# Attention loop rebuilt: 64-row score tiles, fused norms, routing two to four steps earlier

**Profile.** One profiled execution on the slowest core, in us unless ns is written; L12 is line 12 of the kernel. 1 busy time (PEld: TensorE's weight loads), 2 busy tenths in 40 slices (PEclk: granted clock), 3 DMA queues, 4 the chain that ended last, 5 costly groups with the idle time before them and its releaser, 6 DMA issues.

```text
span 398.2 us, 6255 instructions
## 1 busy us (share of the span) xinstructions
PE 322.0 (81%) x2097; PEld 259.2 (65%) x2097; DVE 243.9 (61%) x648; ACT 199.9 (50%) x381; POOL 217.1 (55%) x273
## 2 busy tenths in 40 slices
PE   0798398988889883330599999999999999999970
PEld 0665264555646562220389999899999999998870
DVE  7641436789999997760157655676665666666410
ACT  1354258766575530000266666566666566665700
POOL 5260601445456684577056258486575947665670
PEclk9997579999999995555589999999999999999995
DMA  6930290000021212441744455346444553100120
GB/s 200 356 101 2 95 339 16 28 26 28 1 81 41 69 54 78 142 157 45 227 142 121 158 147 173 116 136 191 134 159 122 173 165 101 48 20 2 46 68 13
DMA packets 34248, 43.00 MB, mean 108 GB/s; under 512 B 4354, under 2 KB 27600, under 8 KB 34088
## 3 DMA queue, kind: packets, MB, share of 16 engines
q1 hardware_dynamic: 28648, 32.84, 27.0%
q0 software_dynamic: 4608, 9.53, 7.2%
q10 hardware_dynamic: 960, 0.23, 0.3%
HBM read 30.71 MB, written 14.81 MB: 114 GB/s over the span
## 4 chain that ended last, share of the span: by engine, by line
PE 61%; issue 9%; ACT 8%; DVE 8%; POOL 6%; DMA 5%; SPq 1%; POOLq 0%; ACTq 0%; DVEq 0%
PE ps_s L1058 23%; PE ps_a L1075 10%; PE ps_f L1075 5%; PE ps_o L1075 5%; POOL slots L431 4%; ACT q_diag L493 4%; DMA x_all<-in_x_dram 3%; PE ps_s L892 2%; PE ps_x L969 2%; DVE row L732 2%; PE ps_x L1037 2%; PE ps_a L1089 1%; ACT oT_sb L541 1%; PE ps_a L942 1%; PE ps_a L945 1%
## 5 line engine op out<-in xcount | busy, mean ns | idle before, releaser
L827 DVE TENSOR_TENSOR w_lo<-w_raw,w_hi 128x512 fp32r<-128x512 f32 x56 | 43.1, 769 | 59.3 <-ACT w_hi L578 59.3
L572 ACT ACTIVATE g_f<-ps_s,b_cols 128x512 f32<-128x512 f32 x64 | 44.1, 689 | 62.5 <-PE ps_s L1058 62.3
L457 POOL DMA_INDIRECT acc<-out_dram,token x32 | 36.2, 1132 | 32.0 <-DMA out_dram<-res,token 21.6
L1058 PE MATMUL ps_s<-x_hi,w_hi 128*128 128x512 f32 x128 | 52.3, 409 | 0.7 <-DVE x_lo L791 0.7
L834 DVE TENSOR_TENSOR g_lo<-g_f,g_hi 128x512 fp32r<-128x512 f32 x64 | 49.2, 768 | 5.2 <-ACT g_hi L582 5.2
L1058 PE MATMUL ps_s<-x_hi,w_lo 128*128 128x512 f32 x128 | 51.4, 402 | 0.0
L1058 PE MATMUL ps_s<-x_lo,w_hi 128*128 128x512 f32 x128 | 51.4, 402 | 0.0
L467 POOL DMA_INDIRECT out_dram<-res,token x32 | 33.7, 1053 | 31.4 <-DVE res L818 24.3
L431 POOL DMA_INDIRECT slots<-row,slot_i x32 | 31.9, 998 | 21.3 <-DVE row L778 13.2
L582 ACT ACTIVATE g_hi<-g_f 128x512 fp32r<-128x512 f32 x64 | 39.8, 622 | 0.3
L578 ACT ACTIVATE w_hi<-w_raw 128x512 fp32r<-128x512 f32 x56 | 34.8, 621 | 0.0
(11 more groups left out here) (214 smaller groups left out, 785.8 us busy)
## 6 DMA issues: line engine op xcount, KB each, us to landing
w_raw<-in_L_ffn_W_dram SPq DMA_DIRECT2D x64, 256.0 KB, 3.0
slots<-pad_row SPq DMA_DIRECT2D x1, 4160.0 KB, 14.9
xg<-slots SPq DMA_DIRECT2D x7, 520.0 KB, 3.9
x_all<-in_x_dram SPq DMA_DIRECT2D x4, 512.0 KB, 9.4
c_all<-in_ctx_dram SPq DMA_DIRECT2D x4, 512.0 KB, 9.7
out_dram<-x_all SPq DMA_DIRECT2D x8, 256.0 KB, 2.1
b_b<-in_L_ffn_b_dram SPq DMA_DIRECT2D x1, 1024.0 KB, 6.9
xg<-slots SPq DMA_DIRECT2D x4, 130.0 KB, 2.2
```

The costliest lines, as they stand in the source:

```text
L457: nc.gpsimd.indirect_dma_start(acc[:, t, :], None, out_rows, bass.IndirectOffsetOnAxis(ap=token[:, e % 3, t:t + 1], axis=0), bounds_check= ...
L572: nc.scalar.activation(g_f[:, g % 3, :], ps_s[:, (g % 2) * CAP:(g % 2 + 1) * CAP], ACT.Gelu, bias=b1_cols[:, g:g + 1]).then_inc(gelu_done, 1)
L827: nc.vector.tensor_tensor(w_lo[(e + 1) % 2][:, j, :], w_raw[:, j, :], w_hi[(e + 1) % 2][:, j, :].bitcast(F32), ALU.subtract).then_inc(w_lo ...
L1058: last = mm(bank, a, b[:, s, k, :], start=(n == 0), stop=(n == 3 * KC - 1))
```

**Timings so far.**

| what | before |
|---|---|
| median of 3 runs | 400.72 us |
| the profiled execution, its time | 399.98 us |
| the profiled execution, its span | 398.2 us |
| VectorE busy, 130 to 140 us of the span | 9.44 of 10 us |
| TensorE busy, same stretch | 8.88 of 10 us |
| ScalarE busy, same stretch | 5.36 of 10 us |
| GpSimd busy, same stretch | 6.29 of 10 us |
| TensorE busy, 150 to 180 us | 9.84 of 30 us, granted clock 0.50 to 0.55 |
| TensorE busy, 200 to 398 us | 186.22 of 198 us, granted clock 0.97 |

**Computes.**

```python
def mlstm_cell(q, k, v):                     # q = layernorm(x), k = v = ctx; S = 256, D = 256, 8 heads of 32
    ig = (concat([q, k, v]) @ igate_w.T + igate_b).T
    fg = (concat([q, k, v]) @ fgate_w.T + fgate_b).T
    cs = cumsum(log_sigmoid(fg))
    log_D = tril(cs[:, :, None] - cs[:, None, :]) + ig[:, None, :]      # -inf above the diagonal
    m = max(log_D, -1)
    C = (einsum('hsd,htd->hst', qh, kh) / sqrt(32)) * exp(log_D - m)
    normalizer = maximum(abs(C.sum(-1)), exp(-m))
    h = einsum('hst,htd->hsd', C / (normalizer + 1e-6), vh)
    return layernorm(h.reshape(S, D)) * ln_scale

x = x + vmap(mlstm_cell)(layernorm(x), ctx, ctx)                        # 8 batches
xf = layernorm(x).reshape(2048, 256)
topv, topi = top_k(xf @ Wr + br, 2)                                     # 8 experts
# each expert takes its first 512 tokens; gates = softmax(topv)
# h = gelu(xg @ W1 + b1); out = h @ W2 + b2; x = x + scatter_add(gate * out)
```

**Patch.** Scores are computed on 64-row halves: `q_diag` holds two heads side by side instead of four, ScalarE fills it with two 128-row operations scaled by a 0-or-SCALE column instead of four 32-row copies, and each product reads 64 rows and 256 columns. The den chain loses one operation, the division is one operation over both tiles, `ln_scale` is applied on VectorE together with the mean, and the residual is added on VectorE with the reciprocal deviation; GpSimd loses both full-width operations. The normalised rows that are routed are written by ScalarE instead of VectorE, and the even tile's sums are copied by ScalarE. The lags fall: row turned 7 to 4, routed 7 to 5, ranked and placed 9 to 6, scattered 9 or 10 to 6. The loop has 21 steps instead of 25. The first expert's weight splits leave the loop for the stretch before it, all but the last three on VectorE. ScalarE's gelu table is loaded at the loop's end. The sums are turned back on TensorE as before.

```diff
         def batch_at(step, lag):
             b = (step - lag) // 2
             return b if (step - lag) % 2 == 0 and 0 <= b < NBATCH else None
+        def place(h):
+            k, j = divmod(h, HPC)
+            return ((j // 2) * 4 + k * 2 + j % 2) * P
...
+            def scatter(b, halves):
+                pool.wait_ge(placed, b + 1)
+                if b == 0:
...
+                    for k in range(2):
...
+                        nc.gpsimd.indirect_dma_start(
+                            slots, bass.IndirectOffsetOnAxis(ap=slot_i[:, b % 2, c:c + 1], axis=0),
+                            row[:, b % ROWS, i, :], None, bounds_check=E * CAP - 1, oob_is_err=False,
+                        ).then_inc(rows_out[b % 2], 16)
...
+            for step in range(STEPS):
...
+                if (b := batch_at(step, 3)) is not None:
+                    pool.wait_ge(x1_stats, b + 1)
+                    if b >= 1:
+                        pool.wait_ge(row_ready, b)
+                    link(nc.gpsimd.tensor_scalar(rs_1[:, :], mv_1[:, :, 1], LN_EPS, None, ALU.add))
+                    link(nc.gpsimd.tensor_tensor(rs_1[:, :], rs_1[:, :], eps_half[:, 0:2], ALU.pow))
+                    for i in range(2):
+                        last = nc.gpsimd.tensor_scalar(nb_1[:, i:i + 1], mv_1[:, i, 0:1], rs_1[:, i:i + 1], -1.0, ALU.mult, ALU.mult)
+                    last.then_inc(x1_rstd, 1)
+                if step == UNITS + 1:
+                    scatter(5, [1])
+                if (b := batch_at(step, 6)) is not None:
+                    scatter(b, [0])
                 if (b := batch_at(step, 2)) is not None:
                     pool.wait_ge(h_stats, b + 1)
                     link(nc.gpsimd.tensor_scalar(rs_h[:, :], mv_h[:, :, 1], LN_EPS, None, ALU.add))
                     nc.gpsimd.tensor_tensor(rs_h[:, :], rs_h[:, :], eps_half[:, 0:2], ALU.pow).then_inc(h_rstd, 1)
...
+                if (b := batch_at(step, 6)) is not None and b != 5:
+                    scatter(b, [1])
...
                     act.wait_ge(s_done, u - 1)
-                for j in range(HPC):
-                    last = nc.scalar.activation(q_diag[DH * j:DH * (j + 1), u % 2, :, j, :],
-                                                xcT[DH * j:DH * (j + 1), u, 0:KC, :], ACT.Copy)
-                    last.then_inc(q_ready, 1)
+                for a in range(2):
+                    last = nc.scalar.activation(q_diag[:, u % 2, :, a, :], xcT[:, u, 0:KC, :], ACT.Identity,
+                                                scale=q_side[:, a:a + 1])
+                last.then_inc(q_ready, 1)
...
+            for step in range(STEPS):
...
+                if (b := batch_at(step, 6)) is not None and b <= 5:
+                    pair_exp(b)
+                if (b := batch_at(step, 5)) is not None:
                     act.wait_ge(row_turned, b + 1)
                     if b >= 1:
                         act.wait_ge(router_done, b)
-                    nc.scalar.activation(rowT[:, :, :], ps_t.rearrange("p (k s) -> p k s", k=KC), ACT.Copy).then_inc(rowT_ready, 1)
+                    nc.scalar.activation(rowT[:, :, :], ps_r.rearrange("p (k s) -> p k s", k=KC), ACT.Copy).then_inc(rowT_ready, 1)
+                if 2 <= step + 1 < UNITS:
+                    diag_queries(step + 1)
...
+                if (b := batch_at(step, 1)) is not None:
+                    act.wait_ge(o_done, 2 * b + 1)
+                    if b >= 1:
+                        act.wait_ge(h_stats, b)
+                    nc.scalar.activation(o_sb[:, 0, :].rearrange("p (h n) -> p h n", h=NH), turned_sums, ACT.Copy
+                                         ).then_inc(o_taken[0], 1)
+                if (b := batch_at(step, 3)) is not None:
+                    act.wait_ge(x1_rstd, b + 1)
+                    if b >= ROWS:
+                        act.wait_ge(rows_out[(b - ROWS) % 2], 64 * ((b - ROWS) // 2 + 1))
+                    for i in range(2):
+                        last = nc.scalar.activation(row[:, b % ROWS, i, 0:D], x_all[:, 2 * b + i, :], ACT.Identity,
+                                                    bias=nb_1[:, i:i + 1], scale=rs_1[:, i:i + 1])
+                    last.then_inc(row_ready, 1)
+                if (b := batch_at(step, 5)) is not None and b >= 6:
+                    pair_exp(b)
+            nc.scalar.preload_act_table_set("gelu_and_others")
...
             nc.vector.memset(gw_all[:, :, :], 0.0)
+            for j in range(HPC):
+                for a in range(2):
+                    last = nc.vector.memset(q_side[DH * j:DH * (j + 1), a:a + 1], SCALE if j % 2 == a else 0.0)
...
+            def first_low(pieces):
+                for j in pieces:
+                    dve.wait_ge(w_hi_ready, j + 1)
+                    nc.vector.tensor_tensor(w_lo[0][:, j, :], w_raw[:, j, :], w_hi[0][:, j, :].bitcast(F32), ALU.subtract
+                                            ).then_inc(w_lo_ready, 1)
...
             nc.vector.tensor_tensor(kfac[:, :], ps_a[:, 512:512 + BH], acol[:, 0, :], ALU.add).then_inc(exps_in, 1)
...
+            def slots_of(b):
+                dve.wait_ge(ranked, b + 1)
+                nc.vector.tensor_tensor(hotrank[:, :, :, :], hot[:, b % 2, :, :, :],
+                                        ps_r[:, 64:64 + 2 * E].rearrange("p (i e) -> p i e", i=2).unsqueeze(2)
+                                        .broadcast_to([P, 2, 2, E]), ALU.mult).then_inc(hot_ranked, 1)
+                dve.wait_ge(hot_ranked, b + 1)
...
+                if b >= 2:
+                    dve.wait_ge(rows_out[b % 2], 64 * (b // 2))
...
+                link(nc.vector.tensor_scalar(gdiff[:, b % 2, :], gexp[:, b % 2, :], 1.0, None, ALU.add))
+                link(nc.vector.reciprocal(rw[:, :, GATE], gdiff[:, b % 2, :]))
+                nc.vector.tensor_tensor(rw[:, :, GATE + 1], gexp[:, b % 2, :], rw[:, :, GATE], ALU.mult)
...
+            def routing(b):
+                dve.wait_ge(router_done, b + 1)
...
+            def heads_joined(b):
+                hh = h_sb[:, b % 2, :, :]
+                if b == 0:
+                    dve.wait_ge(factors_ready, 1)
+                    link(nc.vector.tensor_scalar(floor_n[:, :, :], floor_n[:, :, :], NORM_EPS, None, ALU.add))
+                dve.wait_ge(f_done, b + 1)
+                nc.vector.tensor_tensor(f_sb[:, :].rearrange("p (h n) -> p h n", h=NH),
+                                        ps_f[:, 0:NH * DV].rearrange("p (h n) -> p h n", h=NH),
+                                        qfac[:, b * NH:(b + 1) * NH].unsqueeze(2).broadcast_to([P, NH, DV]),
+                                        ALU.mult).then_inc(f_taken, 1)
+                dve.wait_ge(f_taken, b + 1)
+                dve.wait_ge(o_done, 2 * b + 2)
+                nc.vector.tensor_tensor(o_sb[:, 1, :].rearrange("p (h n) -> p h n", h=NH), turned_sums,
+                                        f_sb[:, :].rearrange("p (h n) -> p h n", h=NH), ALU.add).then_inc(o_taken[1], 1)
+                dve.wait_ge(o_taken[0], b + 1)
+                dve.wait_ge(o_taken[1], b + 1)
+                osb = o_sb[:, :, :].rearrange("p i (h n) -> p (i h) n", h=NH)
+                dn = den[:, :, :].rearrange("p i h -> p (i h)")
+                link(nc.vector.scalar_tensor_tensor(out=dn, in0=osb[:, :, DH], scalar=-1.0, in1=osb[:, :, DH],
+                                                    op0=ALU.mult, op1=ALU.max))
+                link(nc.vector.scalar_tensor_tensor(out=den[:, :, :], in0=den[:, :, :], scalar=NORM_EPS,
+                                                    in1=floor_n[:, :, b * NH:(b + 1) * NH], op0=ALU.add, op1=ALU.max))
+                link(nc.vector.reciprocal(den[:, :, :], den[:, :, :]))
+                link(nc.vector.tensor_tensor(hh.rearrange("p i (h d) -> p (i h) d", h=NH), osb[:, :, 0:DH],
+                                             dn.unsqueeze(2).broadcast_to([P, 2 * NH, DH]), ALU.mult))
+                for i in range(2):
+                    last = nc.vector.bn_stats(stat[:, i, :], hh[:, i, :])
+                link(last)
+                for i in range(2):
+                    last = nc.vector.bn_aggr(mv_h[:, i, :], stat[:, i, :])
+                last.then_inc(h_stats, 1)
+                dve.wait_ge(h_stats, b + 1)
+                for i in range(2):
+                    last = nc.vector.scalar_tensor_tensor(out=hh[:, i, :], in0=hh[:, i, :], scalar=mv_h[:, i, 0:1],
+                                                          in1=lns[:, :], op0=ALU.subtract, op1=ALU.mult)
+                link(last)
+            def x1_of(b):
+                dve.wait_ge(h_rstd, b + 1)
+                for i in range(2):
+                    x1 = x_all[:, 2 * b + i, :]
+                    last = nc.vector.scalar_tensor_tensor(out=x1, in0=h_sb[:, b % 2, i, :], scalar=rs_h[:, i:i + 1], in1=x1,
+                                                          op0=ALU.mult, op1=ALU.add)
+                last.then_inc(x1_ready, 1)
+                dve.wait_ge(x1_ready, b + 1)
```

(159 more changed lines are left out.)

118 lines of the change are left out of this document (26 added, 92 removed).

**Forecast.** VectorE, busy 9.44 of 10 us, was taken to set the late steps, with a new chain through GpSimd and ScalarE tying odd steps. From 400.7 us, 5 off the loop and 15 off the tail gave 381 us, range 370 to 389.

**Outcome.** Change in run time: +2.6%.

The changed kernel takes 410.5 us (median of 4 runs, 409.8 to 412.81), the kernel before 400.67 us (4 runs). The ratio is 1.026, 95% interval 1.021 to 1.031: about 10 us slower. The profiled execution took 410.65 us, with a span of 408.9 us against 398.2.

A forecast was written before the change was run, and what follows sets the result against it.

The forecast's parts named there:

- the loop: First to last score-times-decay product (`cmat`), 93.0 us for 15 steps before: 3 to 6 us less, 5 likeliest.
- the tail: Last `cmat` to TensorE turning the first slots: some 34.5 us with small gaps, against 49.6 before, so 15 us less.
- Its first term: After the last `cmat`, up to the turned sums: 4.6 us.
- The 2 us added for small gaps: After the last `cmat`: single operations added up to 32.5 us, taken as some 34.5 with small gaps.
- early steps: Steps before the first norm: said to fall to about 5.2 us each.
- The scores: TensorE's score products, 1.93 us a step: should fall to near 1.0 if two 64-row tiles run side by side.
- The half of a batch that runs through residual, GpSimd's power and ScalarE's row: Odd steps, from `cmat` through statistics, power and row to the next exponential: about 6.4 us.
- the other half of a batch: The other step of a batch: about 6.3 us of VectorE work once routing runs.
- the new chain through ScalarE: Ties odd steps: `cmat`, residual and statistics, GpSimd's power, small operations, row on ScalarE, next exponential; about 6.4 us.
- The way in which it could end slower: ScalarE, waiting in order for GpSimd's rstd and sums, holds back every exponential: steps 7.5 us, 406 us total; slower 0.03.

**Why the prediction was wrong.**

The forecast was 381 us, in a range of 370 to 389, with 5 us from the loop and 15 from the tail; the kernel took 410.5.

**The tail came out as summed, but not term by term.** It was added up from single operations to 34.5 us, and took 35.3 us against 49.6 before: 14.3 us less, where 15 was forecast. Its first term, 4.6 us from the last score-times-decay product to the turned sums, took 7.5 (170.63 to 178.08 us), as here too the copy of the sums stood on ScalarE behind the rows of the batch before, which waited for GpSimd. The 2 us added for small gaps made up for most of that, which is luck.

**Most single costs were right, the early steps were not.** The scores were taken to fall to about 1.0 us a step, and take 1.09 at full clock. The half of a batch that runs through residual, GpSimd's power and ScalarE's row was put at 6.4 us, and took 6.95. The gain in the loop was to come from early steps of about 5.2 us; the first three took 5.5 each, after 5.4 before.

**The step that failed is the other half of a batch,** put at 6.3 us as the sum of VectorE's work. It took 10.2 to 11.1 us, and VectorE was not what it waited for. The forecast had seen the new chain through ScalarE, but only asked what that chain costs up to the next exponential. It did not follow what else stands in that queue. The copy of the sums that TensorE turns stands behind `row` too, so TensorE had 3.10 us of nothing to do. Then VectorE, which now writes the slots and only then `f_sb` (the copy that frees a bank of TensorE), held back TensorE's state product, and behind it in TensorE's own order the turned rows, the next decay logarithms, the attention product and the scores.

**The main cause of the slower time is this order of work in two queues: it made the loop 28.8 us longer, where the tail gave back 14.3. About half of the harm came by way of TensorE's clock.** With ScalarE's write of the rows moved one step later, behind the exponential and the copy, the kernel took 389.1 us; with VectorE's `f_sb` put back ahead of the score-times-decay product as well, 374.4 us, 36.1 us less than the changed kernel and 26 us less than the kernel before. Nothing of the cheaper arithmetic was touched in these. The loop then took 85.2 us, and a late batch 11.9 us on average, where the forecast had 12.7 (6.4 and 6.3). With both waits left and only three products of 512 columns, whose results nothing uses, put once per batch into TensorE's gap, the kernel took 392.7 us: the granted clock between 60 and 140 us went from 0.81 to 0.98, and 17.8 of those 36.1 us came back. The forecast counted every TensorE operation at full clock, and that held only as long as TensorE had work.

**That the smaller score tiles bring the clock down was ruled out.** With the scores computed twice, so that they lasted as long as before, the kernel took 420.3 us at a clock of 0.77; with both moves made, the clock was 0.98 with the small tiles in place.

**The way in which it could end slower was named,** ScalarE holding back every exponential with steps of 7.5 us and 406 us in all, at a chance of 0.03. The steps were 8.1 us. ScalarE's wait in order was indeed there, but that the time came near 406 us is in part luck: the half of a batch in which the exponential waited took only 6.95 us, and the extra time lay in the other half, through the copy of the sums, `f_sb` and the clock, which this way did not name. The waits that ended last could have been followed through one whole batch, queue by queue, from the diff and the durations.

Two statements of the Trainium skill bear on this. "PSUM — Partial Sum Buffer", section "Engine vs sequencer instructions", says that the queues of ScalarE, VectorE and GpSimd are strictly first in, first out; the trace agrees: ScalarE was idle for 3.96 us ahead of the rows, for the last 2.0 of them with the next exponential's input ready. "TensorE: Matmul & The Clock Gate", section "HAM oscillation — how this bites in real kernels", describes a loop in which TensorE waits for transfers between groups of products and starts each group at half clock again. The trace agrees in the main, with a mean granted clock of 0.59 in the 8.4 us behind the gap; the turn of the sums right behind it still ran at 1.00, and the state product after it at 0.50.

**What to carry to other kernels.**

When an operation moves to another engine, its cost is not its duration but what stands behind it in that engine's queue while it waits. Here 1.2 us of work per batch, moved off the busiest engine, put 4 us of waiting ahead of an exponential; one step later in the queue, ScalarE waited for it for 0.6 us in the whole loop. Before adding up busy time, walk once around the loop through all queues, and where a walk leaves TensorE idle for some microseconds, price what follows at the lower clock.

**What the runs showed of the hardware that was not expected.**

- Products that do nothing can pay: three of 512 columns per batch in a gap of TensorE took the kernel from 410.5 to 392.7 us, with the granted clock between 60 and 140 us up from 0.81 to 0.98.
- The two gaps don't add: removing the second (TensorE waiting for `f_sb`) alone was worth 3.3 us, and 14.7 us once the first (TensorE waiting for the copied sums) was gone.
- A busy share does not tell the clock: TensorE was busy for 64.0 us of 80 both with the scores computed twice and with ScalarE's rows one step later, at a clock of 0.77 and 0.91. A busy time is itself longer at the lower clock.
- With the clock at its lower level TensorE's groups took up to nearly twice their time: the state product 1.22 us instead of 0.69, the attention product 1.91 instead of 1.02 us.
